# First layer's norm by chunks, second modulation after the linear attention, routed low parts of gate and up on VectorE

## The edit

It has three parts. The first layer's statistics, normalised rows, transposes and low parts go by chunks of 512 tokens; the decay tables come ahead of this norm, and the first modulation's gates are finished after it. The second modulation goes behind the linear attention: its first vector is prepared in the middle of it, its matmuls follow it, ScalarE copies the result out in the next norm, and the gates are finished in the mixture of the first block; `vt`, `kd` and `amat` no longer lie in `wmod`. In the routed tiles the low part of gate and up moves from GpSimd to VectorE, behind the low parts of the first two units, and GpSimd does a one-column multiplication ahead of each scatter.

```diff
-        kd = sb("kd", [P, 2, D], where=st)
-        by_wmod = wmod[:, :, :].rearrange("p k n -> p (k n)")
-        AM = H0 * P
-        amat = [sb("amat", [P, HG, 2 * G0, P], where=st)[:, :, :, :],
-                by_wmod[:, 0:AM].rearrange("p (r j m) -> p r j m", r=HG, j=2 * G0)]
-        vt = by_wmod[:, AM:AM + 4 * D].rearrange("p (a n) -> p a n", a=2)
+        kd = wkvu[:, 0, 0:2 * D].rearrange("p (a n) -> p a n", a=2)
+        amat = [sb(f"amat{n}", [P, HG, 2 * G0, P], where=st) for n in range(2)]
+        vt = wqk[:, :, :].rearrange("p k n -> p (k n)").rearrange("p (a n) -> p a n", a=2)
 ...
+        MODULATION = KB * 6 * D + 2 * KB + KB * P + 4 * D + 64
+        sb("modulation_kept", [P, MODULATION], where=st)
 ...
-            sp.dma_start(nslope[:, :], slope.rearrange("h a b -> (a b) h").to_broadcast([P, H0])).then_inc(a_loaded[3], 16)
 ...
-            pool.wait_ge(a_loaded[0], 16)
-            pool.tensor_copy(wqk_hi[:, :, :], wqk[:, :, :]).then_inc(a_split, 1)
 ...
-            pool.wait_ge(a_loaded[1], 16)
-            pool.tensor_copy(wkvu_hi[:, :, :], wkvu[:, :, :]).then_inc(a_split, 1)
 ...
-            pool.wait_ge(mod_step, 10)
-            pool.memset(vt, 0.0).then_inc(a_sel, 1)
 ...
+            pool.wait_ge(a_loaded[0], 16)
+            pool.tensor_copy(wqk_hi[:, :, :], wqk[:, :, :]).then_inc(a_split, 1)
 ...
+            pool.memset(vt, 0.0).then_inc(a_sel, 1)
+            pool.wait_ge(a_loaded[1], 16)
+            pool.tensor_copy(wkvu_hi[:, :, :], wkvu[:, :, :]).then_inc(a_split, 1)
 ...
+            pool.wait_ge(mod_step, 5)
 ...
-                def rows_ready(n):
+                def rows_ready(n, at):
 ...
+                    pool.tensor_tensor(mark[:, at], one[:, :], one[:, :], ALU.mult)
 ...
                 def slot(u, i=None):
-                    if u < TILES - 1:
-                        next_lo(0, half_of(u + 1), number(u, i))
                     if u >= 2:
-                        rows_ready(number(u - 2, i))
-                    if u < TILES - 1:
-                        next_lo(1, half_of(u + 1), number(u, i))
-                    if u >= 2:
+                        rows_ready(number(u - 2, i), slice(u - 2, u - 1) if i is None else bass.ds(i * EVERY + (u - 2), 1))
                         for a in range(2):
                             add_rows(u - 2, a)
 ...
+            def columns(n):
+                dve.tensor_scalar(cols[n][:, 1::2, :], cols[n][:, 1::2, :], 1.0, None, ALU.add).then_inc(mod_step, 1)
+            def columns_out():
 ...
-                dve.tensor_copy(cols[n][:, :, :].rearrange("p v k -> p (v k)"), bank[at % WORK][:, 0:4 * KB]).then_inc(work_free, 1)
+                dve.tensor_copy(cols[0][:, :, :].rearrange("p v k -> p (v k)"), bank[at % WORK][:, 0:4 * KB]).then_inc(work_free, 1)
 ...
-                dve.tensor_scalar(cols[n][:, 1::2, :], cols[n][:, 1::2, :], 1.0, None, ALU.add).then_inc(mod_step, 1)
+                columns(0)
+            def gates_out():
 ...
+                dve.tensor_copy(gates[0][:, :, :], bank[at % WORK][:, 0:2 * D].rearrange("p (a d) -> p a d", a=2)).then_inc(work_free, 1)
+            def least_gates(n):
 ...
-                dve.tensor_copy(g, bank[at % WORK][:, 0:2 * D].rearrange("p (a d) -> p a d", a=2)).then_inc(work_free, 1)
-                dve.wait_ge(work_free, at + 1)
 ...
+            def first_norm():
+                xh, hfb = mo(0)
+                first = work.at() + 2
+                def moments(c):
+                    at, done = slice(c * TC, (c + 1) * TC), 9 * c + TC
+                    statistics(0, range(c * TC, (c + 1) * TC))
+                    dve.wait_ge(n_step[0], done)
+                    dve.tensor_tensor(msum[:, at], stats[:, at, 1], stats[:, at, 4], ALU.add).then_inc(n_step[0], 1)
 ...
+                    dve.scalar_tensor_tensor(vsum[:, at], mdif[:, at], D / 4, vsum[:, at], ALU.mult, ALU.add).then_inc(n_var, 1)
+                def normalised(c):
+                    at = slice(c * TC, (c + 1) * TC)
+                    dve.wait_ge(n_std[0], c + 1)
+                    dve.reciprocal(rstd[:, at], rstd[:, at]).then_inc(n_inv, 1)
+                    dve.wait_ge(n_inv, c + 1)
+                    dve.wait_ge(n_step[0], 9 * c + 9)
+                    if c >= 2:
+                        dve.wait_ge(work_full, first + KB * (c - 1))
+                    for t in range(c * TC, (c + 1) * TC):
+                        dve.tensor_scalar(xh[:, kept(0, t), 0:D], x[:, t, :], msum[:, t:t + 1], rstd[:, t:t + 1],
+                                          ALU.subtract, ALU.mult).then_inc(n_xhat[0], 1)
+                def turned(c):
+                    for k in range(KB):
+                        u, cut = c * KB + k, slice(c * CH, (c + 1) * CH)
+                        dve.wait_ge(work_free, work.next() + 1)
+                        dve.tensor_tensor(h_lo[:, k, cut], hfb[:, u % 4, :], h_hi[:, k, cut].bitcast(F32), ALU.subtract).then_inc(n_lo[0], 1)
+                wide(0)
+                moments(0)
+                moments(1)
+                normalised(0)
+                columns_out()
+                moments(2)
+                normalised(1)
+                gates_out()
+                moments(3)
+                normalised(2)
+                turned(0)
+                normalised(3)
+                for c in range(1, NC_):
+                    turned(c)
+                least_gates(0)
 ...
                     if T + 1 < NT:
                         masked(T + 1)
                     gated(T)
+                    if T == NT // 2:
+                        wide(1)
                     next_state(T)
                     if T + 2 < NT:
                         decayed_keys(T + 2)
 ...
                 lo = Turn()
                 rounds = (T - 1) // 2
                 front(0, 0, 0)
+                columns(1)
+                least_gates(1)
                 with dve.Fori(0, rounds) as i:
                     for turn, per in ((work, sum(m_banks[n]) * NC_), (tile, nf * NC_), (lo, nf * NC_), (y, 2 * NC_), (added, NT)):
                         turn.enter(i, 2 * per)
 ...
+                    def next_lo(k):
+                        if i is None and u == 0 and k == 0:
+                            dve.wait_ge(e_glo, KB)
+                        dve.wait_ge(e_ghi, n(2, k + 3))
+                        dve.tensor_tensor(egu_lo[half_of(u + 1)][:, k, :], raw_gu[:, k, :], egu_hi[half_of(u + 1)][:, k, :].bitcast(F32),
+                                          ALU.subtract).then_inc(e_glo, 1)
 ...
                         if x_ == 1 and more:
                             turned_lo(u + 1, number(u + 1, i))
                         unit_lo(x_)
+                        if x_ < KB and more:
+                            next_lo(x_)
                     dve.wait_ge(e_dhi, n(1, 1))
                     dve.tensor_tensor(edn_lo[half_of(u)][:, :, :], raw_dn[:, :, :], edn_hi[half_of(u)][:, :, :].bitcast(F32),
                                       ALU.subtract).then_inc(e_dlo, 1)
 ...
                 dve.wait_ge(s_free, work_s.at() + S_RING)
                 dve.memset(spare[:, :], 0.0).then_inc(x_done[2], 1)
-            statistics(0, range(NT))
-            modulation(0)
-            norm(0, NT)
             tables()
-            modulation(1)
+            first_norm()
             linear_attention()
+            work.fixed += 2
             if stop >= 1:
                 norm(1, NT - TC)
                 mixture(0)
 ...
+            def first_norm():
+                _, hfb = mo(0)
 ...
+                for c in range(NC_):
+                    at = slice(c * TC, (c + 1) * TC)
+                    act.wait_ge(n_var, c + 1)
+                    act.activation(rstd[:, at], vsum[:, at], ACT.Sqrt, scale=1.0 / D, bias=eps_ln[:, :]).then_inc(n_std[0], 1)
+                act.wait_ge(mod_step, 1)
+                for u in range(NC_ * KB):
+                    k, at, cut = u % KB, work.next(), slice(u // KB * CH, (u // KB + 1) * CH)
+                    scale, shift = cols[0][:, 1, k:k + 1], cols[0][:, 0, k:k + 1]
+                    act.wait_ge(work_full, at + 1)
+                    if u >= 4:
+                        act.wait_ge(n_lo[0], u - 3)
+                    act.activation(hfb[:, u % 4, :], bank[at % WORK][:, :], ACT.Identity, scale=scale, bias=shift)
+                    act.activation(h_hi[:, k, cut], bank[at % WORK][:, :], ACT.Identity, scale=scale, bias=shift).then_inc(work_free, 1)
+            def modulation_out():
+                for to in (cols[1][:, :, :].rearrange("p v k -> p (v k)"), gates[1][:, :, :].rearrange("p a d -> p (a d)")):
+                    at = work.next()
+                    act.wait_ge(work_full, at + 1)
+                    act.activation(to, bank[at % WORK][:, 0:to.shape[1]], ACT.Copy).then_inc(work_free, 1)
 ...
+                if n == 1:
+                    modulation_out()
 ...
-                act.wait_ge(a_sel, 1)
+                act.wait_ge(a_sel, 2)
 ...
```

(57 more changed lines are left out.)

## The computation

```python
def block(x, c, wmod, attn, ffn):
    mod = (silu(c) @ wmod).reshape(1, 6, 1, -1)
    sa, ca, ga, sb, cb, gb = (mod[:, i] for i in range(6))
    ga, gb = [(2 * (g >= 0) - 1) * maximum(abs(g), 0.25) for g in (ga, gb)]
    h = layernorm(x) * (1 + ca) + sa
    x = x + ga * attn(h)
    h = layernorm(x) * (1 + cb) + sb
    return x + gb * ffn(h)
# block 0: attn = linear attention with decay (16 heads of 16, RMS norm, output gate u);
#          ffn = 8 experts of width 96, the top 2 of each token weighted by a softmax of their scores
# block 1: attn = causal softmax attention (16 heads of 128);
#          ffn = one shared expert for every token, and 8 experts of width 704, the top 2 of each token
```

## Baseline

| | |
|---|---|
| time, median of 3 runs | 2373.79 us (2371.79 to 2379.3) |
| the profiled execution's own time, and its span | 2376.48 us, 2374.5 us |
| busy share of the span | TensorE 91%, VectorE 70%, ScalarE 52%, GpSimd 17% |
| granted TensorE clock, mean | 0.97 of full speed |
| operations of VectorE on the first gates | 20.17 to 27.94 us |
| decay tables on ScalarE, with the loading of their table | 45.59 to 52.54 us |
| stretch 2150 to 2200 us (routed tiles): busy us of 50 | TensorE 47.16, VectorE 35.05, ScalarE 33.81, GpSimd 34.40 |
| four routed tiles, by a repeated piece of the chain of waits | 2132.63 to 2187.95 us, 13.8 us each |
| `raw_gu`, from the issue of its load to landing, median | 4.3 us |

### Its profile

The page is one execution under the profiler, slowest core; times in us unless marked ns, Lnnn a source line. Parts: engine busy times, 40 slices in busy tenths (PEclk is TensorE's granted clock), DMA queues, the critical chain, the costliest instruction groups (busy, mean ns, idle before and its releaser), DMA issues.

```text
span 2374.5 us, 37409 instructions
## 1 busy us (share of the span) xinstructions
PE 2167.2 (91%) x13952; PEld 1873.2 (79%) x13952; DVE 1666.9 (70%) x3916; ACT 1227.7 (52%) x2322; POOL 400.0 (17%) x290
## 2 busy tenths in 40 slices
PE   4997896999999999999999999999999789999995
PEld 4785785878887878887887887887887668999995
DVE  4577677777767777767777677677677763666675
ACT  3333333656555555555555555555555443666662
POOL 1102222000100100100000000010000006566772
PEclk7998997999999999999999999999999889999998
DMA  7000001000000000000000000000000112455654
GB/s 218 1 2 11 15 15 36 1 1 1 19 1 1 19 1 1 19 1 1 19 1 1 1 19 1 1 18 1 1 1 1 35 43 101 141 180 185 201 189 156
DMA packets 70105, 98.44 MB, mean 41 GB/s; under 512 B 6460, under 2 KB 60735, under 8 KB 69952
## 3 DMA queue, kind: packets, MB, share of 16 engines
q1 hardware_dynamic: 66208, 87.95, 11.8%
q0 software_dynamic: 3744, 8.43, 1.0%
HBM read 79.77 MB, written 18.43 MB: 41 GB/s over the span
## 4 chain that ended last, share of the span: by engine, by line
PE 67%; DVE 16%; issue 7%; DMA 4%; ACT 3%; POOL 3%; SPq 1%; DVEq 0%; ACTq 0%; POOLq 0%
PE bank L1914 57%; PE bank L2326 6%; DVE x L1505 4%; DVE pT_lo L1476 3%; POOL egu_lo L851 2%; DMA raw_gu<-in_gu_dram 1%; DVE zT_lo L1483 1%; POOL parts L860 1%; DVE prob L1456 1%; PE bank L2005 1%; DMA parts<-ys,xg 1%; DVE QT_lo L1430 1%; PE bank L2024 1%; ACT QT_hi L1819 1%; DMA wmod<-in_wmod_dram 1%
## 5 line engine op out<-in xcount | busy, mean ns | idle before, releaser
L1867 ACT ACTIVATE pT_hi<-bank 128x512 fp32r<-128x512 f32 (+3 forms) x640 | 326.6, 533 | 414.9 <-PE bank L2326 414.7
L1476 DVE TENSOR_TENSOR pT_lo<-bank,pT_hi 128x512 fp32r<-128x512 f32 (+3 forms) x640 | 378.1, 607 | 118.8 <-ACT pT_hi L1867 105.8
L1839 ACT ACTIVATE prob<-prob,nmax 128x1024 f32<-128x1024 f32 (+7 forms) x384 | 343.0, 895 | 76.9 <-DVE nmax L1464 76.6
L1456 DVE TENSOR_SCALAR_CACHE_REDUCE prob<-bank 128x512 f32<-128x512 f32 (+2 forms) x576 | 322.0, 594 | 0.0
L2326 PE MATMUL bank<-ident,prob 128*128 128x128 f32 x2176 | 321.3, 273 | 0.0
L2326 PEld LDWEIGHTS bank<-ident,prob 128*128 128x128 f32 x2176 | 265.6, 141 | 55.0 <-issue 0.4
L1914 PE MATMUL bank<-pT_hi,V_hi 128*128 128x512 f32 (+3 forms) x640 | 261.9, 409 | 36.8 <-DVE pT_lo L1476 36.5
L1914 PE MATMUL bank<-KT_hi,QT_hi 128*128 128x512 f32 (+3 forms) x640 | 260.3, 407 | 26.6 <-DVE prob L1456 24.9
L1914 PE MATMUL bank<-pT_hi,V_lo 128*128 128x512 f32 (+3 forms) x640 | 235.1, 367 | 0.0
L1914 PE MATMUL bank<-KT_hi,QT_lo 128*128 128x512 f32 (+3 forms) x640 | 233.6, 365 | 0.0
L1914 PE MATMUL bank<-KT_lo,QT_hi 128*128 128x512 f32 (+3 forms) x640 | 233.3, 365 | 0.0
(11 more groups left out here) (335 smaller groups left out, 5153.5 us busy)
## 6 DMA issues: line engine op xcount, KB each, us to landing
raw_gu<-in_gu_dram SPq DMA_DIRECT2D x48, 704.0 KB, 4.3
raw_dn<-in_down_dram SPq DMA_DIRECT2D x24, 640.0 KB, 4.2
rows<-blank SPq DMA_DIRECT2D x1, 5934.0 KB, 30.1
xg<-rows SPq DMA_DIRECT2D x23, 258.0 KB, 2.8
part<-parts SPq DMA_DIRECT2D x8, 512.0 KB, 7.1
wmod<-in_wmod_dram SPq DMA_DIRECT2D x2, 1536.0 KB, 9.7
x<-in_x_dram SPq DMA_DIRECT2D x4, 512.0 KB, 9.1
wkq<-in_w_k_dram SPq DMA_DIRECT2D x16, 128.0 KB, 2.2
```

The lines of the kernel that those rows point to most:

```text
L1456: ins = dve.tensor_scalar(p[:, at0 + c * CH:at0 + c * CH + n], b[:, 0:n], 1.0, LOWEST, ALU.mult, ALU.max, accum_out=p[:, at0 + width + c:a ...
L1476: dve.tensor_tensor(pT_lo[:, s, r0:CH], bank[S_RING + s][:, r0:CH], pT_hi[:, s, r0:CH].bitcast(F32), ALU.subtract).then_inc(s_plo, 1)
L1839: return act.activation(p, p, ACT.Exp, bias=nmax[:, q, r:r + 1], accum_out=rsum[:, half, q, r:r + 1])
L1867: act.activation(pT_hi[:, s, r0:CH], bank[S_RING + s][:, r0:CH], ACT.Copy).then_inc(s_phi, 1)
```

## On the chip

The edit saved 1.1% of the run time.

The changed kernel takes 2349.01 us (median of 4 runs, 2345.62 to 2350.54) against 2374.76 us of the kernel before (its three runs above and one more): a ratio of 0.9891, 95% interval 0.9873 to 0.9908, or 25.7 us less. The profiled execution's span is 2348.8 us against 2374.5 us. TensorE is busy 92% of it, VectorE 72%, ScalarE 53%, GpSimd 10%.

A forecast was written before the change was run, and what follows sets the result against it. It took the chain through the second modulation to bound the start, and TensorE, 94% busy and waiting on late products, the routed tiles. 2373.8 - 23 + 3 - 15 = 2339 us; predicted 2340 us, between 2324 and 2358.

The forecast's parts named there:

- The start, forecast at -23 us: Before the linear attention: with the second modulation off the path, ScalarE's first projection comes at about 38.5 instead of 61.50 us.
- the features complete at 38.5 us: First layer's norm: features done at about 38.5 us instead of 44.8, with ScalarE's first projection taken there.
- 7.8 us off for the first gates: First layer's norm: it no longer has the first gates' 7.8 us ahead, but the decay tables, about 8 us, instead.
- The second modulation, forecast to give back 3 us: After the linear attention: matmuls of 6.98 and 3.64 us nearly fit TensorE's 11.81 us idle; gates in the mixture, +3 us.
- The routed tiles, forecast at -15 us: Last 320 us: low parts on VectorE end eh_lo's 3.31 us beside GpSimd; 0.65 us from each of 23 tiles.
- capped it by TensorE's idle time: Routed tiles: TensorE is busy 94%, so it can give at most 0.8 us of a 13.9 us tile.
- the forecast's 1.5 us: Routed tiles: each low part on VectorE costs about 1.5 us, an estimate scaled from 0.69 us for 512 elements.
- The rival, a longer reload loop on VectorE: Routed tiles: VectorE frees raw weights later, stretching tiles 0.9 us or more; 20 us lost, 2374 us; chance of same 0.05.

The follow-up runs named there:

- the start alone: The changed kernel with the routed low parts put back on GpSimd, ahead of its scatter; 2359.09 us against 2372.85 us, ratio 0.9937.
- the routed part alone: The kernel before with the routed low parts on VectorE and GpSimd's scatter first in its slot; 2364.16 us against 2372.85 us, ratio 0.9959.

## Afterwards

### Why the forecast held, and where its steps did not

The forecast was 2340 us, in a range of 2324 to 2358 us; measured were 2349.0 us. Direction and range held. The main cause of the gain of 25.7 us is twofold: the second modulation left the path to the linear attention (11.1 us at its start), and in the routed tiles the scatter no longer stands behind the low parts, so that the next weights come in time and TensorE never waits (13.8 us, by the same events in both traces). Each part alone also made the kernel faster: the start alone took 2359.1 us, the routed part alone 2364.2 us, each against 2372.9 us.

**The start, forecast at -23 us, gave -11.1 us: the right mechanism, mis-sized by half.** The forecast had the features complete at 38.5 us, and the first projection taken at once. They were complete at 48.05 us, and it was taken at 50.41 us. What stood between complete features and the first projection fell from 16.7 to 2.4 us, as the forecast had it, but the features themselves came 3.3 us later than before where it had them 6.3 us sooner. The sum took 7.8 us off for the first gates. Most of that was no work of theirs: three of the four operations ran beside GpSimd's split of the attention's weights into high and low parts, and for the second modulation, with GpSimd idle, the same four took 2.2 us. The third of them, first and second time, in the timeline of VectorE before:

```profile
23.69 3.52 DVE L952 TENSOR_SCALAR gabs<-gabs 128x512 f32<-128x512 f32 x1
...
59.27 0.43 DVE L952 TENSOR_SCALAR gabs<-gabs 128x512 f32<-128x512 f32 x1
```

The split stayed in place, and the new order puts the norm's first rows beside it, which the old norm had run with GpSimd quiet. Four normalised rows then took 5.39 us and an addition on four columns (the modulation's scale) 3.27 us; with the split moved to VectorE they took 1.38 and 0.17 us, the first projection came 3.9 us sooner in spite of 3.2 us of added work, and the kernel took 2344.7 us. So 7.1 us of the miss of 11.9 (50.41 less 38.5) is shown. For the remaining 4.8 us the trace points to two places that were not tried: ScalarE takes the norm's square roots of all four chunks before it reads out the first transposed one, which begins at 36.5 us though the first chunk had been transposed at 28.6 us; and TensorE's first products come only after the last chunk is read out, 2.4 us between the features and the first projection. No run moved the second modulation, the tables or the chunks of the norm one at a time; that the modulation is what left the path is read from the chains of waits.

The Trainium skill (SBUF — State Buffer, SBUF: two separate sides) says that VectorE and GpSimd share a pair of ports by an exclusive lock, held for a whole instruction: on VectorE's side by operations in a two-port mode, and by those with two inputs in SBUF against a GpSimd operation that reads SBUF. The trace agrees: VectorE's held instructions end just behind GpSimd's end (26.57 us for the rows, 26.42 us for GpSimd's copy; 29.95 us for the columns, 29.92 us for the subtraction). Four statistics of the next norm that overlapped a fill of GpSimd (195.51 to 196.92 us, the fill from 196.11) were not held: they took 1.41 us, and 1.40 us with GpSimd quiet.

**The second modulation, forecast to give back 3 us, gave back nothing.** Its products took 8.6 us inside the 11.8 us in which TensorE had stood idle, and the changed kernel was 9.9 us ahead both before and behind them; with its gates in the mixture of the first block passed, it was still 9.9 us ahead at the first score product.

**The routed tiles, forecast at -15 us, gave -13.8 us, by another cause.** The forecast saw VectorE's eh_lo (the low part of a unit's product of gate and up) at 3.31 us beside GpSimd's subtraction, and a late product, and put TensorE's gap down to that. With only the order of loads changed in the old kernel, the second half of gate and up asked for ahead of the wait for the scatter and the load of rows, and with GpSimd subtracting as before, eh_lo still took 3.1 to 3.2 us, but TensorE was busy 160.00 of 160 us, the tile took 13.04 us and the kernel 2358.9 us, 15.7 us less. And with GpSimd free of arithmetic but its scatter held back until the low parts were done, eh_lo took 0.69 us and the tile 18.45 us. What had made the gap was the second half of the weights: it was asked for behind the scatter, ScalarE waited 2.75 us for it, and eh_hi (the high part), eh_lo and the next product stood behind ScalarE. From one such high part of the weights to the next, the loop through GpSimd's low part, the scatter, the load of rows and the weights' load filled 13.73 us without an instruction of VectorE, so the held eh_lo did not set the length of a tile. That the size came out nearly right is luck as far as the cause goes: the forecast capped it by TensorE's idle time, which holds for either cause. The low part itself took 1.62 us on VectorE; the forecast's 1.5 us was called a scaling of 0.69 us for 512 elements, which gives 1.9 us for 1408.

**The rival, a longer reload loop on VectorE that costs 0.9 us a tile, did not happen as the change stands,** but it is near: the changed kernel with nothing but a wait for the low parts put ahead of the scatter took 2457.8 us, with 18.45 us a tile, which is what that loop costs when the scatter is in it.

**What the forecast did not have** nearly cancels: the linear attention lost 1.2 us, the softmax attention 2.6 us, and the norm with the shared expert between them and the routed tiles gained 5.3 us. The first cannot be put down to the change: the same linear attention took 145.0 us in the trace of the changed kernel and 142.5 us in that of the changed kernel with the routed low parts back on GpSimd. The last comes with TensorE's granted clock some 19 us into the shared expert (whose first product is at 1918.5 us before and 1911.5 us after): 0.69 before and 0.92 after over 22 us, each a mean over its two levels, 2.4 GHz (1.00) and 1.2 GHz; in the 22 us ahead TensorE had full clock and was busy 18 us in both. All five kernels measured with the routed low parts on VectorE had 0.92 there, and the three with them on GpSimd had 0.69, 0.69 and 0.77; why is not settled, and no run was made for it. By stretch, before and then after (the third number from the end is the granted clock):

```profile
1938.00:1960.00 22.00, 21.31 (x117) 20.64 (x118) 8.96 (x33) 3.18 (x4) 4.11 (x5) 0.69 0.33 117
```

```profile
1930.70:1952.70 22.00, 21.14 (x136) 19.73 (x137) 10.62 (x36) 4.47 (x6) 5.50 (x6) 0.92 0.36 128
```

### What to carry to other kernels

When an engine issues loads in program order, read what each load stands behind: a load that waits for one engine's store can delay another engine's weights, and asking for the weights first was worth 15.7 us here, no less than moving the arithmetic with the scatter first (8.7 us by the medians; 13.8 us in the routed tiles of its trace, against 16.8 us). The swap was not run together with the new start. Where two suspects overlap in every tile, cap the gain by the idle time of the engine that bounds, and remove one suspect at a time before naming the cause. Work moved to a new time takes the durations of its new neighbours: ask what GpSimd does in SBUF beside each VectorE instruction of a shortened path, and whether an operation that is taken off the path was working there or being held.

### What the runs showed of the hardware

An instruction of VectorE on 128x4 elements took 3.27 us beside a subtraction of GpSimd on 128x1536, and 0.17 us without it. The hold is not tied to arithmetic: a single-input VectorE instruction on 128x16 elements beside GpSimd's fill of 32x4096 took 2.88 us (in the kernel before, 210.20 to 213.08 us; the fill ended at 213.05). The same subtraction of 128x1408 took GpSimd 3.2 to 4.1 us in the kernel before and VectorE 1.62 us in the changed one.
